# One more wait on TensorE between two experts of a mixture-of-experts layer

### What does this kernel compute?

```python
def attn(x, Wq, Wk, Wv):
    q, k, v = x @ Wq.T, x @ Wk.T, x @ Wv.T
    fq, fk, fv = fft(q), fft(k), fft(v)            # along the width
    mem = cumsum(fk * fv, axis=-2)                 # along the tokens
    return ifft(mem * conj(fq)).real

def ffn(x, ...):
    shared = silu(xf @ sw_gate) * (xf @ sw_up) @ sw_down
    gate = softmax(xf @ gate_w); topw, topi = top_k(gate, 2)
    topw = topw / (topw.sum(-1, keepdims=True) + 1e-20)
    w = zeros((T, 8)).at[arange(T)[:, None], topi].add(topw)
    y = einsum('etf,efd->etd', silu(h) * u, ew_down)   # h, u: all 8 experts, all tokens
    return shared + einsum('etd,te->td', y, w)

x = x + attn(layernorm(x), Wq, Wk, Wv)
x = x + ffn(layernorm(x), ...)
```

### What does the change do?

The first gate chain of an expert (`fm == 0`, `which == 0`) gets one more wait: for VectorE's accumulation of the fourth token tile (`tl == 3`) of the expert before. The token is cleared at the start of each block, so the first of a block's nine experts has no such wait. The other edits pass the token on.

```diff
+PEPACE = 1
...
-    def chain512(bank_ap, bank_key, parts, reads=None):
+    def chain512(bank_ap, bank_key, parts, reads=None, extra_waits=()):
...
-                 inc=(k == n - 1))
+                 inc=(k == n - 1),
+                 extra_waits=extra_waits if k == 0 else ())
...
     def tt_op(o, a, b, alu, reads, writes, inc=True):
-        emit("vector", ...
+        return emit("vector", ...
...
+        pace_tok = None
         for e_i in range(NEXP):
...
-                    chain512(bank_ap, bkey, parts)
+                    ew = ()
+                    if PEPACE and fm == 0 and which == 0 and pace_tok is not None:
+                        ew = (pace_tok,)
+                    chain512(bank_ap, bkey, parts, extra_waits=ew)
...
                 if e_i == 0:
-                    tt_op(xap_, xap_, acc[:, :], OP.add, (xk_,) + akeys, (xk_,))
+                    atok = tt_op(xap_, xap_, acc[:, :], OP.add, (xk_,) + akeys, (xk_,))
                 else:
...
-                    emit("vector",
+                    atok = emit("vector",
...
+                if tl == 3:
+                    pace_tok = atok
```

More of the change, by code:

```diff
@@ L269, in tt_op @@
     def tt_op(o, a, b, alu, reads, writes, inc=True):
-        emit("vector", lambda e, oo=o, aa=a, bb=b, op_=alu: e.tensor_tensor(oo, aa, bb, op_),
-             reads=reads, writes=writes, inc=inc)
+        return emit("vector",
+                    lambda e, oo=o, aa=a, bb=b, op_=alu: e.tensor_tensor(oo, aa, bb, op_),
+                    reads=reads, writes=writes, inc=inc)
     def pl_op(o, a, b, alu, reads, writes, inc=True):
@@ L655, in _build @@
                 if e_i == 0:
-                    tt_op(xap_, xap_, acc[:, :], OP.add, (xk_,) + akeys, (xk_,))
+                    atok = tt_op(xap_, xap_, acc[:, :], OP.add, (xk_,) + akeys, (xk_,))
                 else:
                     wcol = WMUL[:, tl * 8 + (e_i - 1): tl * 8 + e_i]
-                    emit("vector",
-                         lambda e, o=xap_, i0=acc[:, :], s=wcol, i1=xap_:
-                         e.scalar_tensor_tensor(o, i0, s, i1, OP.mult, OP.add),
-                         reads=(xk_, "wmul") + akeys, writes=(xk_,), inc=True)
+                    atok = emit("vector",
+                                lambda e, o=xap_, i0=acc[:, :], s=wcol, i1=xap_:
+                                e.scalar_tensor_tensor(o, i0, s, i1, OP.mult, OP.add),
+                                reads=(xk_, "wmul") + akeys, writes=(xk_,), inc=True)
+                if tl == 3:
+                    pace_tok = atok
                 if e_i == NEXP - 1:
```

### Where does the old version spend its time?

One profiled execution on the slowest core, in us unless ns is written; L12 is line 12 of the kernel. 1 busy time (PEld: TensorE's weight loads), 2 busy tenths in 40 slices (PEclk: granted clock), 3 DMA queues, 4 the chain that ended last, 5 costly groups with the idle time before them and its releaser, 6 DMA issues.

```text
span 3828.9 us, 48597 instructions; the slowest of 8 cores (3800.9 to 3828.9 us)
## 1 busy us (share of the span) xinstructions
PE 3585.5 (94%) x17024; PEld 1632.7 (43%) x17024; DVE 1177.2 (31%) x1784; ACT 725.0 (19%) x1472; POOL 401.7 (10%) x374
## 2 busy tenths in 40 slices
PE   3667888789999999999999999999999999999999
PEld 1233333334444444444444444444444444444444
DVE  0052323223233332323333332334233322323222
ACT  1223111112111311122111311123111321111110
POOL 0000000001210032001210032001310032000000
PEclk8888999889999999999999999999999999999999
DMA  9316899984233533334233522344233522344333
GB/s 204 68 39 110 184 189 197 204 226 177 111 132 143 188 120 121 133 149 175 116 119 145 198 110 109 136 158 170 110 118 158 190 118 100 133 175 175 132 156 119
DMA packets 105197, 556.97 MB, mean 145 GB/s; under 512 B 10112, under 2 KB 10240, under 8 KB 49152
## 3 DMA queue, kind: packets, MB, share of 16 engines
q1 hardware_dynamic: 72288, 490.93, 33.5%
q0 software_dynamic: 32672, 62.93, 11.6%
HBM read 543.36 MB, written 73.40 MB: 161 GB/s over the span
## 4 chain that ended last, share of the span: by engine, by line
PE 86%; DMA 9%; DVE 2%; issue 1%; ACT 1%; DVEq 0%; POOL 0%; ACTq 0%; POOLq 0%; SPq 0%
PE PB L217 36%; PE PA L217 36%; DMA SLOTS<-ewu 6%; PE PC L217 5%; PE PD L217 5%; PE PE L217 4%; DMA SLOTS<-wk 1%; PE PTR L259 1%; DMA SLOTS<-wv 0%; DMA y<-X 0%; DMA BINV<-b_inv 0%; DMA AINV<-a_inv 0%; DMA XLNTA<-c_re 0%; ACT XLNTB L266 0%; ACT XLNTA L266 0%
## 5 line engine op out<-in xcount | busy, mean ns | idle before, releaser
L217 PE MATMUL PA<-XLNTB,SLOTS 128*128 128x512 bf16 x4608 | 1056.5, 382 | 102.6 <-DMA SLOTS<-ewu 99.5
L217 PE MATMUL PB<-XLNTB,SLOTS 128*128 128x512 bf16 x4608 | 1048.9, 381 | 1.0 <-ACT SSB L635 1.0
L217 PEld LDWEIGHTS PA<-XLNTB,SLOTS 128*128 128x128 bf16 x4608 | 449.7, 98 | 653.1 <-issue 123.4
L217 PEld LDWEIGHTS PB<-XLNTB,SLOTS 128*128 128x128 bf16 x4608 | 452.2, 98 | 549.1 <-issue 15.5
L217 PE MATMUL PA<-SLOTS,HU 128*128 128x512 bf16 x2304 | 520.8, 379 | 0.0
L217 PE MATMUL PB<-SLOTS,HU 128*128 128x512 bf16 x2304 | 520.8, 379 | 0.0
L270 DVE TENSOR_TENSOR HU<-SSB,PA 128x512 bf16<-128x512 bf16 x288 | 198.1, 688 | 940.9 <-PE PA L217 899.1
L270 DVE TENSOR_TENSOR HU<-SSB,PB 128x512 bf16<-128x512 bf16 x288 | 198.1, 688 | 799.9 <-PE PB L217 758.3
L635 ACT ACTIVATE SSB<-PA 128x512 bf16<-128x512 f32 x288 | 172.0, 597 | 1176.1 <-PE PA L217 1149.3
L217 PEld LDWEIGHTS PA<-SLOTS,HU 128*128 128x128 bf16 x2304 | 224.9, 98 | 268.5 <-issue 0.7
L217 PEld LDWEIGHTS PB<-SLOTS,HU 128*128 128x128 bf16 x2304 | 224.8, 98 | 268.6
(11 more groups left out here) (101 smaller groups left out, 1601.3 us busy)
## 6 DMA issues: line engine op xcount, KB each, us to landing
SLOTS<-wsc SPq DMA_DIRECT2D x378, 1024.0 KB, 7.2
wsc<-SLOTS SPq DMA_DIRECT2D x54, 1024.0 KB, 10.6
X<-x SPq DMA_DIRECT2D x32, 512.0 KB, 4.9
SLOTS<-ewg POOLq DMA_DIRECT2D x16, 1024.0 KB, 17.8
SLOTS<-ewu POOLq DMA_DIRECT2D x16, 1024.0 KB, 26.2
SLOTS<-ewd POOLq DMA_DIRECT2D x16, 1024.0 KB, 36.8
y<-X SPq DMA_DIRECT2D x32, 512.0 KB, 5.7
SLOTS<-wq POOLq DMA_DIRECT2D x1, 2048.0 KB, 25.7
```

The costliest lines, as they stand in the source:

```text
L217: e.matmul(o, l, r, start=st, stop=sp),
```

### How fast was the old version?

| what | value |
|---|---|
| time, median of 2 runs | 3843.26 us (3832.41 to 3854.12) |
| time of the profiled execution | 3830.42 us |
| its span (slowest core) | 3828.9 us |
| spans of the 8 cores | 3800.9 to 3828.9 us |
| mean granted clock of the cores | 0.971 to 0.975 |
| PE busy | 3585.5 us, 94% |
| DVE busy | 1177.2 us, 31% |
| ACT busy | 725.0 us, 19% |
| POOL busy | 401.7 us, 10% |
| HBM traffic over the span | 161 GB/s |

### What was predicted before the run?

The prediction took TensorE, busy for 479.49 of 480 us from 960 us on, to bound the kernel. 44 pauses of 1.70 us give 75 us; 3843 + 75 = 3918 us, range 3885 to 3942 us.

### Faster or slower?

The edit cost 1.9% of the run time.

The changed kernel takes 3909.92 us (median) against 3844.07 us. The medians hold some executions in which a die ran at a lower clock; the comparison, here and in the experiments, leaves those out and gives a ratio of 1.0193, interval 1.017 to 1.0216. That is 74 us more (0.0193 x 3844; 65 to 83 us by the interval). One of the six compared executions of the kernel before took 3854.12 us, the other five 3825.65 to 3834.01, 3830.5 on average. The seven of the changed kernel took 3908.5 us on average: against those five the loss is 78 us.

A forecast was written before the change was run, and what follows sets the result against it.

The forecast's parts named there:

- What bounds the kernel there: From 960 us on: TensorE sets the time, busy for 479.49 of 480 us at clock 1.00, so every stop is paid in full.
- The price of a pause: Next expert's first gate chain: starts at about 3535.82 instead of 3534.13, 0.14 us after the accumulation ends; 1.70 us lost each time.
- The total: Whole kernel: 3843 + 75 = 3918 us, just under 2% slower, range 3885 to 3942 us.
- The count of pauses: Expert boundaries: 64 waits, eight swallowed in block one, two of eight covered in blocks two to seven; 6 x 6 + 8 = 44.
- The first block gives the pauses back: First block: TensorE already waits 72.8 us for expert weights, halfway through the same chain; these waits swallow the eight pauses.
- The clock holds: After pauses: clock should hold; strongest way to clear slowdown is half clock some 4 us, 2 us more each, about 4005 us.
- Chances: Whole kernel: faster by over 2% 0.02, within 2% 0.55, slower by over 2% 0.43.

### Why was the prediction right?

**Main cause.** The wait puts VectorE's last accumulation of an expert onto TensorE's path, where TensorE had no idle time to give. Before, the next gate chain ran during that accumulation. From 900 us on the trace shows 44 pauses, 37 of about 1.82 us and 7 of 1.76 us, 79.7 us in all, against a measured 74 us (65 to 83). With the same wait put one chain of eight matmuls later, so that they run during the accumulation, the kernel was back at the time of before: ratio 1.0008, interval 0.9996 to 1.002. What costs is TensorE's empty time and not the wait.

**What bounds the kernel there: right.** The forecast read that TensorE was busy for 479.49 of 480 us at clock 1.00 and would pay every pause in full. After, 340 matmuls fewer (13515 for 13855) fit between 900 and 3800 us, 73 us of work, at a clock still of 1.00.

**The price of a pause: a little too small.** The forecast took 1.70 us (by its own figures 1.69), with a release that reaches TensorE 0.14 us after the end of another engine's instruction. Behind this accumulation it took 0.26 us (end at 952.97 + 1.28 = 954.25, matmul at 954.51), and the pause is 1.82 us; 44 x 0.12 = 5 us were missed. The 0.14 had been read behind one ScalarE activation and taken for every instruction.

**The total: near, in part by luck.** The forecast was 3843 + 75 = 3918 us, the time 3910, inside the range. The 3843 was the middle of two executions, 3832.41 and 3854.12 us; with the experiments the kernel before took 3824.58 to 3830.39 us in eleven executions, 3828 in the middle. So the start was 13 to 15 us too high and the loss 5 us too low by the trace, and the two errors partly cancel: 3830 + 80 is 3910. The 74 us of the first comparison, which looks like a hit on 75, is low because of one execution of 3854.12 us among the six of the kernel before; with the wait in blocks two to eight alone the kernel took 3907 us, 79 us above 3828.

**The count of pauses: right.** The forecast had sixty-four waits, 12 of them covered in blocks two to seven by attention matmuls queued between two experts, 8 without a cost in the first block, and 44 left; the trace has 44. Where only 8 matmuls stand in between, the down chain began at 1109.99 and the gate chain at 1115.25, 5.26 us later; the 16 of the down chain and these 8 take 5.18, so 0.08 us is left over even there.

```profile
1109.99 3.62 PE L218 MATMUL PB<-SLOTS,HU 128*128 128x512 bf16 x16
...
1115.25 2.96 PE L218 MATMUL PA<-XLNTB,SLOTS 128*128 128x512 bf16 x13
```

**The first block gives the pauses back: right.** The forecast said that waits for expert weights would swallow them, and put these halfway through the same chain. They stand at the start and in the middle of the up chain, which reads `ewu` and comes right behind the gate chain; the argument is the same. With the new waits in the first block only, the ratio was 1.0 (0.9987 to 1.0012), though the trace shows the pauses. With them in all blocks but the first it was 1.0203 (1.0173 to 1.0232), the whole slowdown. At one boundary the wait for weights was 1.72 us instead of 5.14 with the pause ahead of it. With the accumulation stretched, so that the pauses were about 3 us, all waits for these weights together were 70.5 us instead of 99.5.

**The clock holds: right, by less than it looked.** The forecast named a fall of the clock as the strongest way to a larger loss. After 44 pauses, none of which cost more than 1.91 us, the first 16 matmuls took 3.61 us every time. The forecast leaned on a pause in the first block over which the clock read 0.96. That was the mean of four microseconds: in the kernel before it was 1.00 from 670 to 672 us, 0.92 from 672 to 674 and 0.50 from 674 to 676. With the accumulation stretched by one more pass of 1.23 us, the clock fell to 0.50 after 28 of the 43 pauses that were about 3 us long, at 1.65 us each. That kernel lost about 195 us where 140 had been expected from idle time; its trace has 146 us of lost idle time and 46 us at the lower clock.

**Chances.** The share given to a loss over 2% (0.43) was fair: the interval reaches from 1.017 to 1.0216, and 79.7 us by the trace would be 2.1% of 3828.

### What carries over to other kernels?

On an engine that is busy all the time, price a new wait as the distance from the point where the engine could go on to the release, times the places where nothing else is queued in between. A pause at a place where the engine then waits for transfers anyway was free here. If a wait is needed, put it behind work that does not depend on it: one chain of eight matmuls later, this one cost nothing that could be measured. And the price need not grow in proportion: pauses of about 3 us cost their length and, in 28 of 43 cases, a further 1.65 us of slower matmuls after them.

### What did the runs show of the hardware that was not expected?

- The path from another engine to TensorE has more than one length: 0.26 us from the end of the 128x1024 accumulation out of PSUM to the matmul, against 0.14 us behind the activation in the kernel before. The engine is not the reason, since VectorE's 128x512 product also released a matmul in 0.14 us (858.45 + 0.69 = 859.14, matmul at 859.28). Nor is the read of PSUM: the extra pass of the stretched accumulation, which works on X alone, took 0.25 us (1004.05 + 1.23 = 1005.28, matmul at 1005.53). The slow VectorE instructions are all 128x1024, but a 128x128 ScalarE copy took about 0.25 us once too (end at 293.04 + 1.33 = 294.37, matmul at 294.61), so the size alone does not explain it; the reason stays open. Of the kernel before:

```profile
858.45 0.69 DVE L270 TENSOR_TENSOR HU<-SSB,PA 128x512 bf16<-128x512 bf16 x1
...
859.28 1.02 PE L217 MATMUL PA<-XLNTB,SLOTS 128*128 128x512 bf16 x4 [0.32 <-DVE HU L270]
```

- Idle times of 1.6 to 1.7 us never lowered the clock, in 44 cases; idle times of 2.98 us did so only in some cases and not in others with the same 2.98 us ahead of them (1624.15 and 1465.93 us in the trace with the longer accumulation). It was not at random: on that core, in each of blocks three to seven, the same four of the six long pauses were followed by a slow start and the same two were not. The clock still read 1.00 through the pause and fell only after the matmuls had started again. What decides which restarts are hit stays open.
